# Spreading 48 weight copies over a recurrence instead of issuing them in one go

### What does this kernel compute?

```python
x = x + attn(layernorm(x))      # projections, row scalings, recurrence over chunks, output projection
h = layernorm(x)
top = argmax(h @ Wr + br)       # one of 4 experts per token
for e in range(4):
    h1 = relu(h @ We1[e] + be1[e])
    out = out + (top == e) * (h1 @ We2[e] + be2[e])
x = x + out
```

### What does the change do?

Each pair of copies now waits in GpSimd's queue until a chunk step has ended: the first pair for step 4, the next for step 8, the last for step 96 of 128. The copies themselves, their order and the wait that precedes the use of the tables are the same.

```diff
         if jc == 0:
 
             for c in range(8, 32):
+
+                eng.wait_ge(k.sem.s_b, 4 * (c - 7))
                 eng.dma_start(dr["w1b"][(c - 8) * 128:(c - 7) * 128, :], dr["we1t"][c * 128:(c + 1) * 128, :]).then_inc(k.sem.d_cast, 16)
                 eng.dma_start(dr["w2b"][(c - 8) * 128:(c - 7) * 128, :], dr["we2t"][c * 128:(c + 1) * 128, :]).then_inc(k.sem.d_cast, 16)
```

### What does the profiler show before the change?

How to read it: one execution, slowest core, us unless ns; L and a number is a source line. 1 busy time by engine, 2 the same in 40 slices (tenths; PEclk the granted TensorE clock), 3 DMA queues, 4 the chain that set the end, 5 groups by cost and what they waited for, 6 DMA issues and landing times.

```text
span 4270.6 us, 36492 instructions; the slowest of 8 cores (4187.8 to 4270.6 us)
## 1 busy us (share of the span) xinstructions
PE 2094.8 (49%) x9812; PEld 1048.2 (25%) x9812; DVE 1163.6 (27%) x3493; ACT 710.3 (17%) x2189; POOL 272.9 (6%) x313
## 2 busy tenths in 40 slices
PE   5262011144444444444444444444444745999998
PEld 0021000021111111111111111111111443666665
DVE  0600000333333333333333333333333330011010
ACT  1011000011111111111111111111110011322322
POOL 0002000000000000000000000000000001333331
PEclk9586555555555555555555555555556657999999
DMA  3019999300000000000000000000002464650610
GB/s 86 0 18 106 109 109 108 43 1 1 1 1 1 1 1 1 1 1 1 1 1 1 1 1 1 1 1 1 1 1 87 69 115 92 206 207 17 199 32 2
DMA packets 61818, 172.55 MB, mean 40 GB/s; under 512 B 41352, under 2 KB 42304, under 8 KB 49856
## 3 DMA queue, kind: packets, MB, share of 16 engines
q0 software_dynamic: 53888, 144.64, 19.6%
q1 hardware_dynamic: 7744, 25.58, 1.9%
HBM read 345.42 MB, written 70.27 MB: 97 GB/s over the span
## 4 chain that ended last, share of the span: by engine, by line
PE 42%; DVE 16%; DMA 15%; issue 14%; ACT 9%; DVEq 3%; another core or an unknown queue 0%; ACTq 0%; SPq 0%; POOL 0%; POOLq 0%
PE pq L543 8%; PE pq L556 7%; DMA sb_c_headsel<-c_headsel 7%; DVE qibt L688 5%; PE pq L447 5%; PE pq L482 4%; PE pq L478 4%; ACT qbt L950 4%; ACT pbt L951 3%; DMA x2d<-big 2%; DMA sb_c_selrow<-c_selrow 2%; PE pq L472 2%; PE pq L390 2%; PE pq L502 2%; DVE vvt L685 1%
## 5 line engine op out<-in xcount | busy, mean ns | idle before, releaser
L685 DVE CAST vvt<-pq 128x128 bf16<-128x128 f32 x896 | 261.5, 292 | 605.7 <-PE pq L472 605.7
L472 PE MATMUL pq<-vvt,qibt 128*128 128x128 bf16 x896 | 237.0, 264 | 291.2 <-DVE vvt L680 206.0
L543 PE MATMUL pq<-big 128*128 128x256 bf16 x2816 | 333.8, 283 | 45.1 <-ACT big L962 23.3
L950 ACT CAST qbt<-pq 128x128 bf16<-128x128 f32 x640 | 169.6, 265 | 1091.2 <-PE pq L482 1091.2
L482 PE MATMUL pq<-pbt,qbt 128*128 128x128 bf16 x640 | 170.0, 266 | 351.0 <-DVE qibt L688 351.0
L478 PE MATMUL pq<-qbt,pbt 128*128 128x128 bf16 x768 | 203.6, 265 | 279.2 <-ACT pbt L951 279.1
L556 PE MATMUL pq<-big 128*128 128x512 bf16 x1408 | 308.9, 379 | 0.0
L543 PEld LDWEIGHTS pq<-big 128*128 128x128 bf16 x2816 | 284.2, 101 | 95.1 <-issue 50.3
L688 DVE TENSOR_TENSOR qibt<-pq,sb_c_identb 128x128 bf16<-128x128 f32 x768 | 222.6, 290 | 263.2 <-PE pq L478 262.3
L962 ACT ACTIVATE big<-pq,big 128x256 bf16<-128x256 f32 x352 | 165.4, 473 | 477.0 <-PE pq L543 430.9
L285 POOL DMA_DIRECT2D wstr<-woT x8 | 7.1, 884 | 3012.7 <-PE pq L502 2984.0
(11 more groups left out here) (206 smaller groups left out, 2344.3 us busy)
## 6 DMA issues: line engine op xcount, KB each, us to landing
w1b<-we1t POOLq DMA_DIRECT2D x24, 1024.0 KB, 227.3
w2b<-we2t POOLq DMA_DIRECT2D x24, 1024.0 KB, 236.4
big<-xT SPq DMA_DIRECT2D x2, 8192.0 KB, 28.8
x2d<-big SPq DMA_DIRECT2D x16, 513.0 KB, 10.3
big<-we2t POOLq DMA_DIRECT2D x8, 1024.0 KB, 34.8
big<-we1t POOLq DMA_DIRECT2D x8, 1024.0 KB, 49.8
wstr<-wwT POOLq DMA_DIRECT2D x8, 256.0 KB, 4.7
wstr<-woT POOLq DMA_DIRECT2D x8, 256.0 KB, 4.5
```

What stands on the lines that cost most here:

```text
L472: nc.tensor.matmul(pk[4][:, 0:128], k.qibt[:, QS + cur], k.vvt[:, cur], start=True, stop=True).then_inc(k.sem.s_app, 1)
L543: mm = nc.tensor.matmul(pk[i % 3][:, 0:256], k.w1(c)[:, kc, fi * 128:(fi + 1) * 128], k.xhT(b % 2)[:, kc, :], start=(kc == 0), stop=(kc == ...
L685: v.tensor_copy(k.vvt[:, nxt], pk[4][:, 0:128]).then_inc(k.sem.s_vv, 1)
L950: s.copy(k.qbt[:, QS + nxt], pT[:, 128:256])
```

### What were the times without the change?

| | |
|---|---|
| time, median of 3 runs | 4264.77 us (4258.35 to 4278.64) |
| time of the profiled execution | 4272.2 us |
| span of the profiled execution, slowest core (5) | 4270.6 us |
| spans of the eight cores | 4187.8 to 4270.6 us |
| moved by DMA on that core | 172.55 MB |

### What was expected?

The prediction took TensorE's waits for small loads, in series with the matmuls, to lie on the path that sets the end. From 4265 us it took 332 saved and added 12 given back: 3945 us, between 3895 and 4010.

### What happened to the run time?

The edit saved 8.0% of the run time.

| | before | after |
|---|---|---|
| median time | 4266.0 us (4 runs) | 3927.4 us (4 runs) |
| ratio | 1 | 0.9198, 95% interval 0.9163 to 0.9233 |
| span of the profiled execution, slowest core | 4270.6 us (core 5) | 3918.2 us (core 7) |
| bytes moved by DMA on that core | 172.55 MB | 172.55 MB |

The change makes the kernel about 339 us faster.

A forecast was written before the change was run, and what follows sets the result against it.

The forecast's parts named there:

- The wait for small loads is the cost: Decay scales and key norms: headsel waits fall from 277.7 to about 24 us, selrow from 99.0 to about 21; 332 saved.
- alone it was put at 3 us: Decay scales and key norms without the copies: a small load takes about 3 us, at most a larger quiet load's 4.5 us.
- The matmuls stay as they are: Stage of decay scales and key norms: the matmuls stay, 45.87 us busy in that stretch.
- an allowance of 0.5 us a pair: Recurrence: descriptor writing or instruction fetches delayed behind a pair of copies give back 0.5 us a pair, 12 us in all.
- The way to a slower kernel (4413 us): Recurrence: every pair stalls it for its whole 20 us flight, 480 us back against 332 saved; slower given 0.03.

### Why was the prediction right?

The main cause: the burst of 48 copies kept the DMA engines 95% busy just while fifteen loads of 4 KB (eight of headsel, seven of selrow), each into a single buffer, were on the path that sets the end. With the copies moved into the recurrence, TensorE's waits for them fell from 376.7 us (277.7 for the headsel tile, 99.0 for the selrow tile) to 29.9 us (17.3 for ScalarE's squares, 12.6 for selrow), and the kernel went from 4266.0 to 3927.4 us. The forecast was 3945 us, faster, in a range of 3895 to 4010 us.

- *The wait for small loads is the cost.* Confirmed. With the copies left in their burst, but the eight headsel selectors loaded once at the start, the kernel took 3999.9 us against 4256.9 us: 257 us came back with no change to the copies, and the squares beside the burst took 1.92 us as without it, the matmuls of the stage 39.9 us against 37.6. The selrow loads, left as they were, still cost 96.3 us there.
- *Behind the burst a small load takes 14 to 36 us; alone it was put at 3 us.* The mechanism was right, the size of the load alone too long: it lands in 1.5 us. Taking the 4.5 us of a 256 KB load away from the burst as its bound led to that. With 1.5 us the selrow waits shrink to 12.6 us and not to 21 us, and the headsel waits vanish behind ScalarE's square of 1.9 us: 17.3 us and not 24 us. The two savings together were 347 us and not the 332 us of the forecast.
- *The matmuls stay as they are.* Missed, by a small term. In the norm stage their busy time fell by some 8 us, from 45.87 us (two selrow matmuls, 0.59 us, counted in) to 37.47 us, since the granted clock of the stretch rose from 0.56 to 0.82 when waits of 36 us between the groups of matmuls became waits of 2 us. With this term the sum is 347 + 8 = 355 us; on core 7 of the two traces the stage is 351.6 us shorter.
- *The copies cost the recurrence 12 us, an allowance of 0.5 us a pair.* They cost nothing: from the first to the last chunk step 2338.5 us before, 2338.8 us after on the same core. With a single pair of copies in place of 24 it was 2341.0 us, and the kernel took 3928.2 us.
- *The way to a slower kernel (4413 us), that instruction fetches queue behind each pair as the selector loads did and stall the recurrence.* No stall showed. With all 48 copies in one burst from the first chunk step on, at a DMA share of 0.96 over 470 us, the recurrence took 2338.8 us and the kernel 3913.3 us. In that time 23 packets of instructions were fetched. The one selector load of the recurrence issued beside that burst made no wait either; it was issued at 736 us and first used at 801 us, some 65 us later.

The misses, loads 15 us, clock 8 us and allowance 12 us, all lie towards a shorter time and add up to 35 us. The median lies 18 us below the forecast, and the interval of the ratio is 30 us wide, so the remaining 17 us can't be told from noise. No miss made up for another.

The Trainium skill's page "DMA: Bandwidth & Descriptors", section "Queues, rings and completion order", says that a DMA engine takes turns between the queues that have work, a packet at a time. The traces agree in so far as a 4 KB load on SyncE's queue lands in 11 to 16 us (8 rows of 512 B) or about 36 us (128 rows of 32 B) while the copies are queued on GpSimd's, not behind all 475 us of them; no run here varied the size of a packet.

### What carries over to other kernels?

Before you issue a large background copy, look at the stage that will run beside it: if its waits end on small loads, put the copy where nothing waits for a transfer. Here 48 copies of 1 MB cost 347 us of waiting beside fifteen 4 KB loads and nothing beside a recurrence that runs from on-chip memory. Spreading it out made no difference there (3913.3 us in one burst, 3927.4 us spread), since that stage has no load on its path; the place is what counted. Where the copy can't move, load the small tiles once, ahead of it: done for the eight headsel loads alone, that brought 257 of the 339 us.

### What did the runs show of the hardware?

- A load of 4 KB (the headsel tile) lands in 1.5 us alone and in a median of 36.0 us beside a queue of copies, 24 times as long. The engines' own work keeps its durations beside the same copies: a square 1.92 us with and without them, an operation of VectorE in the recurrence a mean of 0.29 us under the burst (177.83 us for 611) and behind it (504.24 us for 1731).
- The same 4 KB takes 11 to 16 us when it is 8 rows of 512 B and 36 us when it is 128 rows of 32 B, beside the same burst. That the number of rows is the reason was not tried.
- 470 us at a DMA share of 0.96, in which 23 packets of instructions were fetched, left the pace of the recurrence undisturbed: 1.71 matmuls per us under it, 1.70 behind it.
- The granted clock of the norm stage, a mean over stretches at 1.2 and at 2.4 GHz, rose from 0.56 to 0.82 of 2.4 GHz once its matmul groups stood 2 us apart and not 36 us; the median matmul there went from 1012 to 592 ns. With the loads gone from the stage and the copies still beside it, the median was 603 ns.
